# Selective scan: product and scan taken in turn on VectorE, and an earlier placement of GpSimd's quarter

## The edit

VectorE takes the first product, the first scan, the second product and the second scan in turn. ScalarE's placement of the quarter moves from the unit `h == 1` to `h == 0`, and waits for the previous period's second scan in place of this period's second product. VectorE's wait for the placed quarter moves from the second scan to the second product.

```diff
@@ scalar @@
                                 act.activation(both(keep[u % 2])[:, :, 1:T], of_pair(steps, h, c)[:, :, 1:T], ACT.Exp,
                                                scale=decay[:, 1, h * NS + n:h * NS + n + 1]).then_inc(keep_ready.sem, 1)
-                                if h == 1:
+                                if h == 0:
                                     act.wait_ge(half_made.sem, half_made.at(NS * c + n))
-                                    act.wait_ge(add_ready.sem, add_ready.at(units * c + u))
+                                    act.wait_ge(hidden_ready.sem, hidden_ready.at(units * c + u - 1))
                                     act.activation(add_ps[:, wide + T:2 * wide], add_half[:, :], ACT.Copy).then_inc(half_placed.sem, 1)
@@ vector @@
                             else:
+                                dve.wait_ge(half_placed.sem, half_placed.at(NS * c + n))
                                 ins = dve.tensor_tensor(add_ps[:, wide:wide + T], of_pair(drive, 1, c)[:, 0, :], b_ps[:, 0, 0:T], ALU.mult)
                             ins.then_inc(add_ready.sem, 1)
...
                             dve.wait_ge(keep_ready.sem, keep_ready.at(units * c + u))
                             dve.wait_ge(add_ready.sem, add_ready.at(units * c + u))
-                            if h == 1:
-                                dve.wait_ge(half_placed.sem, half_placed.at(NS * c + n))
                             dve.wait_ge(seen_ready.sem, seen_ready.at(units * c + u - 2))
...
                         def recur(c, follows):
                             for n in range(NS):
                                 inputs(c, n, 0)
-                                inputs(c, n, 1)
                                 recurrence(c, n, 0)
                                 if follows and n == 1:
                                     add_output(c - 1)
+                                inputs(c, n, 1)
                                 recurrence(c, n, 1)
                                 if follows and n == 0:
                                     gate(c - 1)
```

## The computation

```python
def selective_scan(u, dt, A, Bm, Cm, Dp):
    dA = jnp.exp(dt[..., None] * A)
    dBu = (dt * u)[..., None] * Bm[:, :, None, :]
    def step(h, inp):
        dA_t, dBu_t, C_t = inp
        h = dA_t * h + dBu_t
        return (h, jnp.einsum('bdn,bn->bd', h, C_t))
    h0 = jnp.zeros((u.shape[0], u.shape[2], A.shape[1]), u.dtype)
    _, ys = jax.lax.scan(step, h0, (dA.swapaxes(0, 1), dBu.swapaxes(0, 1), Cm.swapaxes(0, 1)))
    return ys.swapaxes(0, 1) + u * Dp
```

## The kernel as it stood

| what | value |
|---|---|
| time, median of 3 runs | 2363.18 us (2338.89 to 2365.59) |
| profiled execution: time, span | 2356.91 us, 2354.9 us |
| mean granted TensorE clock | 0.864 |
| busy of the span: PE, DVE, ACT, POOL | 1689.6, 1563.1, 907.8, 765.8 us |
| busy in 840 to 880 us, inside the recurrence: PE, DVE, ACT, POOL | 31.57, 37.91, 19.46, 33.76 us of 40 |
| granted clock there | 1.00 |
| all scans (256) | 423.6 us busy |
| first, second product on VectorE (128 each) | 916 ns, 542 ns, median |
| GpSimd's quarter (128) and its placement by ScalarE (128) | 918 ns mean, 486 ns median |

### One profiled run, no edit

The page is one execution under the profiler, slowest core; times in us unless marked ns, Lnnn a source line. Parts: engine busy times, 40 slices in busy tenths (PEclk is TensorE's granted clock), DMA queues, the critical chain, the costliest instruction groups (busy, mean ns, idle before and its releaser), DMA issues. The chain is left out here.

```text
span 2354.9 us, 28440 instructions
## 1 busy us (share of the span) xinstructions
PE 1689.6 (72%) x10010; PEld 1081.5 (46%) x10010; DVE 1563.1 (66%) x2473; ACT 907.8 (39%) x1686; POOL 765.8 (33%) x623
## 2 busy tenths in 40 slices
PE   3727877772677773756899999932599996957387
PEld 2413444341344341634577777721244445736365
DVE  5689999858999997855355445366666663651445
ACT  3435444434444442222343443311466662320132
POOL 0059888702888883000000000100356660000000
PEclk9959999986899997778799999855799997968689
DMA  3025444400544442000000000000000000000000
GB/s 126 7 52 127 118 114 113 102 5 2 121 116 119 120 114 77 25 1 0 1 2 2 2 2 2 2 0 0 1 1 1 1 1 1 1 3 8 4 1 14
DMA packets 42834, 88.70 MB, mean 38 GB/s; under 512 B 8005, under 2 KB 25669, under 8 KB 42053
## 3 DMA queue, kind: packets, MB, share of 16 engines
q1 hardware_dynamic: 42693, 86.89, 14.2%
HBM read 84.57 MB, written 1.53 MB: 37 GB/s over the span
## 5 line engine op out<-in xcount | busy, mean ns | idle before, releaser
L730 DVE TENSOR_TENSOR_SCAN hidden<-keep,add_ps 128x746 f32<-128x746 f32 x256 | 423.6, 1692 | 4.4 <-ACT add_ps L703 2.5
L698 ACT ACTIVATE keep<-steps,decay 128x744 f32<-128x744 f32 x256 | 234.3, 916 | 242.9 <-DVE hidden L730 242.8
L657 PE MATMUL y_ps<-flipped,early_weights 128*128 128x512 f32 (+3 forms) x512 | 193.0, 500 | 65.6 <-POOL flipped L782 65.6
L1461 DVE TENSOR_REDUCE f_tops<-f_s_ps 128x1 f32<-128x256 f32 (+2 forms) x384 | 134.9, 413 | 139.6 <-PE f_s_ps L1295 139.4
L782 POOL TENSOR_TENSOR flipped<-hidden,c_all 128x746 f32<-128x746 f32 x128 | 209.8, 1639 | 45.6 <-DVE hidden L730 45.5
L1799 POOL TENSOR_SCALAR a_probs<-a_probs,a_inverse 128x373 f32<-128x373 f32 (+1 forms) x128 | 161.5, 1275 | 110.3 <-DVE a_inverse L1958 110.3
L1432 ACT ACTIVATE f_probs<-f_r_ps 128x746 f32<-128x746 f32 (+2 forms) x192 | 109.5, 581 | 192.0 <-PE f_r_ps L1354 192.0
L657 PEld LDWEIGHTS y_ps<-flipped,early_weights 128*128 128x128 f32 x512 | 87.8, 189 | 169.3 <-POOL flipped L782 129.6
L634 PE MATMUL b_ps<-bc_parts,spread 128*128 128x373 bf16 x256 | 65.8, 340 | 110.7 <-DVEq L708 96.7
L1253 POOL TENSOR_TENSOR f_answers<-f_weighted,f_present 128x192 f32<-128x192 f32 x32 | 18.9, 592 | 371.3 <-DVE f_weighted L1504 371.3
L1291 PE MATMUL f_s_ps<-f_k,f_q 64*128 64x128 f32 (+2 forms) x768 | 131.9, 425 | 0.8 <-ACT f_values L1412 0.4
(11 more groups left out here) (363 smaller groups left out, 3654.9 us busy)
## 6 DMA issues: line engine op xcount, KB each, us to landing
c_all<-bc_rows SPq DMA_DIRECT2D x128, 373.0 KB, 3.5
b_half<-bc_rows SPq DMA_DIRECT2D x128, 186.5 KB, 4.0
late_weights<-w SPq DMA_DIRECT2D x1, 3762.5 KB, 12.6
early_weights<-w SPq DMA_DIRECT2D x1, 2165.5 KB, 18.8
rows<-r SPq DMA_DIRECT2D x1, 2128.0 KB, 12.7
x_sb<-x SPq DMA_DIRECT2D x1, 1544.0 KB, 6.3
sel_f<-sel SPq DMA_DIRECT2D x1, 1024.0 KB, 14.2
a_in_line<-a_o SPq DMA_DIRECT2D x64, 11.7 KB
```

The lines of the kernel that those rows point to most:

```text
L657: mm = pe.matmul(y_ps[:, h * wide + lo:h * wide + hi], ident, seen[u % 8][:, lo:hi], start=False, stop=(n == NS - 1), skip_group_check=True)
L698: act.activation(both(keep[u % 2])[:, :, 1:T], of_pair(steps, h, c)[:, :, 1:T], ACT.Exp, scale=decay[:, 1, h * NS + n:h * NS + n + 1]).the ...
L730: dve.tensor_tensor_scan(hidden[u % 2], keep[u % 2], add_ps[:, h * wide:(h + 1) * wide], 0.0, ALU.mult, ALU.add)\
L1461: dve.tensor_reduce(tops[g][0:m, qt, col:col + 1], s_ps[0:m, slot(k), 0:w], AX.X, ALU.max, negate=True).then_inc(s_drained, 1)
```

## A guess before measuring

The prediction took VectorE to bound the kernel where the change acts. It summed 2363 + 34 (hand-overs) + 4 (joints) to about 2400 us and predicted 2398 us, 8 times in 10 between 2368 and 2422.

## Timing with the edit

New time over old: 1.0215, so slower.

The changed kernel took 2404.9 us (median of 4 runs, 2402.37 to 2411.28) against 2364.3 us before (the median of 4 runs too, where the table above has 3): 40.6 us more. The ratio is 1.0215, with a 95% interval of 1.0159 to 1.0271. It is slower, by about 2%; whether by more or by less than 2% these runs leave open.

A forecast was written before the change was run, and what follows sets the result against it.

The forecast's parts named there:

- VectorE bounds the recurrence: In the recurrence, VectorE never stops during a 4.49 us period; only 4.4 us of idle time precede the 256 scans.
- The loss is the hand-over from product to scan: In the recurrence, each product-scan step loses about 0.13 us, two steps in each of 128 periods, 34 us.
- The joints between groups of batches: Where groups of two batches meet, TensorE's later spread of B adds some 0.6 us at six joints, 4 us.
- The earlier placement: ScalarE's placement of the quarter in the recurrence: already hidden, so what ScalarE no longer waits for is worth nothing.
- The strongest danger: Spread of B stalls each period's first product some 0.3 us more: 38 us, 2438 us; slower by over 2%, chance 0.24.
- The chances: For the whole kernel's time: faster by over 2% 0.02, within 2% 0.74, slower by over 2% 0.24.

## Looking back

### Why the prediction was right, and which of its terms were mis-sized

The main cause: the new order puts each product directly ahead of the scan that reads it, so VectorE waits for its own write, twice in each of the 128 periods. Each such hand-over costs 0.17 to 0.18 us by the starts, and a period grew from 4.49 to 4.87 us. The change added 40.6 us (2364.3 to 2404.9). With the placement of the quarter left out of both orders, taking product and scan in turn took 2405.4 us and taking both products first 2358.5 us, 46.9 us from the order of four instructions and nothing else. A memset of 96 columns ahead of every scan was free in the new order (2403.8 us, against 2404.9 without it) and cost 26 us in the old one (2391.1 against 2365.6 us), so the added time is a hole and no work.

The prediction was 2398 us, with 2368 to 2422 as its range. Its terms add up to 2401 us (2363 + 34 + 4); the forecast lies 3 us under that, for no reason given. Step by step:

- *VectorE bounds the recurrence and has no idle time to give.* Right. Its periods were 4.49 us before, back to back. Of the 45.3 us by which the profiled span grew, 41.3 us lie between the first and the last product of the two layers.
- *The loss is the hand-over from product to scan, about 0.13 us each.* The mechanism was right, and this is the term that was mis-sized: it measured 0.18 us behind the first product and 0.17 us behind the second. I had taken the gap of 0.04 us from a reduce and the instruction that reads it. There, by the trace's records, the reader itself carries the wait, and such gaps are 0.03 to 0.04 us at 746 columns too. The scan has a separate wait instruction ahead of it, which carries the wait for the product: the gap is 0.09 us, and 0.13 us when the product's is the first of the two semaphores in that instruction. So the two hand-overs and 0.03 us on the other steps make 0.38 us a period and not 0.27, and 0.38 x 128 = 49 us, not 34.
- *The joints between groups of batches cost 4 us more.* Wrong in sign. VectorE's waits of the kind that comes at the joints fell: for TensorE's output from 16.0 to 12.3 us, for the spread of B from 15.8 to 13.3 us, together 6.2 us given back. The starts say the same: what the two layers took beyond 63 median periods each fell from 43.6 to 36.7 us. A slower VectorE leaves TensorE more time to catch up; that this is why they fell was only argued. 49 - 6 = 43 us stands against 45.3 us between the two profiled spans and 40.6 us between the medians. That the forecast sum of 38 us came near was partly luck: the two errors, 15 us too little and 10 us too much, lay on opposite sides.
- *The earlier placement is worth nothing.* Right: without it the changed kernel took 2405.4 us. In the trace of the changed kernel the quarter is in place at 649.68 (649.19 + 0.49) and the second product starts at 651.43.
- *The strongest danger, that the later spread of B falls behind TensorE's sums and stalls the first product by 0.3 us a period.* It did not come. The spread ends at 647.63 (647.14 + 0.49), and the product that reads it starts at 648.79, so 1.16 us are to spare. TensorE waited for VectorE instead:

```profile
647.14 0.49 PE L634 MATMUL b_ps<-bc_parts,spread 128*128 128x373 bf16 x2 [1.88 <-DVE add_ps L721]
...
648.79 0.92 DVE L718 TENSOR_TENSOR add_ps<-drive,b_ps 128x746 f32<-128x746 f32 x1
649.19 0.49 ACT L703 ACTIVATE add_ps<-add_half 128x373 f32<-128x373 f32 x1 [1.51 <-POOL add_half L771]
```

- *The chances.* I gave 0.74 to a change within 2%. The measured ratio of 1.0215 lies just past that line, and the line lies inside its interval (1.0159 to 1.0271). With the hand-over sized at 0.18 us the sum before the joints would have been 2413 us, and the chance of slower by over 2% should have been near one half.

Two pages of the Trainium skill bear on the cause, and they pull in different directions. The Trainium skill, "Perfetto Trace Analysis", section "Per-engine timelines", says that the next VectorE instruction may begin to fetch once the one ahead has finished executing, while the reported end comes later, with the write acknowledged, and the semaphore travels after that. The trace agrees: without a wait on the neighbour the next start was 0.09 us ahead of the reported end, with such a wait 0.03 to 0.13 us behind it. The Trainium skill, "VectorE: DVE Perf Modes", section "The DRAIN you can't avoid", says of eight copies in a chain that a semaphore after each costs nothing extra against one after the last. No run here repeats that chain; for an instruction that waits for the one directly ahead the measurement differs, 0.18 us a time here, and it decides.

What was not tried: either half of the change alone, that is the new order with the placement in its old place, and the early placement with both products first. The two parts were told apart with the placement left out. Nor was the new order tried with the product's wait on the scan itself: with a gap of 0.035 us in place of 0.09 it would save about 0.11 us a period, 14 us in all, an estimate from the gaps above, and would still be slower than the old order.

### What to carry to other kernels

On an engine that has no idle time, keep at least one independent instruction between a write and its reader: here 128 periods with two such pairs each cost 41 us, and a memset of 0.14 us ran in each hole for nothing. Price a dependent hand-over as the overlap lost plus the gap gained, from starts and ends in the timeline, and take it from a pair with the same kind of wait: whether the reader carries it or a separate wait instruction does decided more here than the size of the operands. The idle column shows only about half of the cost. Before moving independent work out from between two dependent instructions, ask what it was hiding.

### What the runs showed of the hardware

- How long VectorE's next instruction starts after the reported end of the one that it waits for depends on what carries the wait: 0.035 us where the reader itself does (the same for 12 and for 746 columns written), 0.09 us where a separate wait instruction has it as the second of two semaphores, 0.13 us where that instruction has it as the first. Moving it from second to first took the period from 4.87 to 4.96 us; I had expected the opposite. Why the order of the two matters was not found.
- A product of 48 columns with both inputs in SBUF took 0.18 us while GpSimd was idle and 1.40 us beside GpSimd's product, and ended 0.07 us after it. 256 such products made the changed kernel 11.7% slower and the kernel before 6.2%. The kernel's own products, with one input in PSUM, took 0.92 us beside the same GpSimd work. The Trainium skill, "GPSIMD Engine Reference", section "Specifications", lists GpSimd's SBUF interfaces as shared with VectorE, in contention with VectorE instructions that have two SBUF inputs; the trace agrees with that (1.40 against 0.18 us).
- A memset of one column added 0.02 us and one of 96 columns 0.09 us to the kernel before, less than its recorded 0.06 and 0.14 us, since it overlaps a neighbour: the 96-column memset starts 0.01 us after the product's end but 0.03 us before the end of a scan, and the scan behind it starts 0.08 us before the memset's own end.
